# New places in the turn for side work, and a setup split over the first two turns

## The diff under test

The ticks of `PLAN` and `WHEN` get other values, and with them the order of the side work on each engine and the rotation of banks. TensorE and ScalarE leave out waits on a bank semaphore that a later wait on the same semaphore covers (`wait_taken`). In the beginning, 17 of 25 loads stay ahead of the first sequence's load and 8 go behind it, with a semaphore of their own; the decay tables (`lam`, and the scaling of `cT`) are made between the first two turns, in scratch of their own (`su`); the zero fill is 10, 30 and 32 transfers behind the loads of the first three sequences, where it was 36 and 36 behind those of two.

```diff
 PLAN = [
-    (ENDING, {"a1_0": 9, "a1_1": 6, "o1_0": 11, "o1_1": 14}),
-    (GLOBAL, {"a0_0": 42, "a0_1": 40, "o0_0": 43, "o0_1": 45}),
-    (BETWEEN, {"yT0": 0, "yT1": 4, "p1_0": 2, "p1_1": 5, "p1_2": 8, "p1_3": 10, "k1": 23, "q1_0": 24, "q1_1": 26, "q1_2": 26, "q1_3": 28}),
+    (ENDING, {"a1_0": 9, "a1_1": 6, "o1_0": 11, "o1_1": 13}),
+    (GLOBAL, {"a0_0": 42, "a0_1": 42, "o0_0": 43, "o0_1": 45}),
+    (BETWEEN, {"yT0": 0, "yT1": 4, "p1_0": 3, "p1_1": 5, "p1_2": 8, "p1_3": 10, "k1": 23, "q1_0": 24, "q1_1": 26, "q1_2": 26, "q1_3": 28}),
     (GATE, {"ffn0": 10, "ffn1": 13}),
-    (BACK, {"zT0": 22, "zT1": 21, "logit": 23, "count": 24}),
-    (RECUR, {"u0_0": 24, "u0_1": 24, "u1_0": 37, "u1_1": 36, "out0": 51, "out1": 57}),
-    (FRONT, {"xT0": 11, "xT1": 12, "p0_0": 20, "p0_1": 22, "p0_2": 25, "p0_3": 30, "had0": 30, "had1": 30, "k0": 46, "q0_0": 49, "q0_1": 49, "q0_2": 49, "q0_3": 52, "qT": 39}),
+    (BACK, {"zT0": 21, "zT1": 19, "logit": 23, "count": 24}),
+    (RECUR, {"u0_0": 23, "u0_1": 23, "u1_0": 37, "u1_1": 37, "out0": 53, "out1": 58}),
+    (FRONT, {"xT0": 16, "xT1": 15, "p0_0": 20, "p0_1": 22, "p0_2": 25, "p0_3": 30, "had0": 31, "had1": 31, "k0": 50, "q0_0": 51, "q0_1": 51, "q0_2": 51, "q0_3": 54, "qT": 38}),
 ]
...
 WHEN = {
-    "stats": 2, "normed": 9, "rstd": 5, "r1": 11, "xT0": 13, "xT1": 11, "p0_0": 20, "p0_1": 23, "p0_2": 26, "p0_3": 28,
-    "p1_0": 4, "p1_1": 5, "p1_2": 8, "p1_3": 11, "square0": 32, "square1": 11, "rope_half0": 31, "rope_half1": 11, "sums0": 36, "sums1": 13,
-    "turned0": 36, "turned1": 15, "rn0": 35, "rn1": 16, "scaled0": 37, "scaled1": 17, "hi0": 38, "hi1": 19, "low0": 42, "low1": 21,
-    "had0": 34, "had1": 34, "round": 36, "qT": 40, "k0": 47, "q0_0": 49, "q0_1": 49, "q0_2": 49, "q0_3": 55, "k1": 24,
+    "stats": 3, "normed": 9, "rstd": 5, "r1": 11, "xT0": 17, "xT1": 16, "p0_0": 20, "p0_1": 23, "p0_2": 26, "p0_3": 28,
+    "p1_0": 5, "p1_1": 5, "p1_2": 8, "p1_3": 11, "square0": 35, "square1": 11, "rope_half0": 34, "rope_half1": 11, "sums0": 39, "sums1": 13,
+    "turned0": 39, "turned1": 15, "rn0": 38, "rn1": 16, "scaled0": 43, "scaled1": 19, "hi0": 42, "hi1": 20, "low0": 45, "low1": 22,
+    "had0": 33, "had1": 35, "round": 38, "qT": 41, "k0": 48, "q0_0": 51, "q0_1": 51, "q0_2": 52, "q0_3": 58, "k1": 22,
...
-    "squares": 1, "yT0": 1, "yT1": 6, "a0_0": 42, "o0_0": 44, "o0_1": 46, "a1_0": 7, "o1_0": 12, "o1_1": 15, "x1": 16,
-    "rstd2": 16, "xn2": 19, "zT0": 23, "zT1": 22, "skip": 24, "logit": 24, "logit_exp": 24, "count": 25, "scatter": 27, "u0_0": 25,
-    "u0_sum": 28, "u0_scan": 33, "u0_turn": 33, "u0_hid": 34, "u1_0": 38, "u1_sum": 43, "u1_scan": 45, "u1_turn": 45, "u1_hid": 48, "out0": 54,
-    "out1": 56, "load_x": 3, "store_x1": 13, "load_x1": 16, "store_idx": 32, "store_s": 55, "r0": 18, "r1_": 23, "r2": 32, "r3": 7,
+    "squares": 1, "yT0": 1, "yT1": 6, "a0_0": 42, "o0_0": 44, "o0_1": 48, "a1_0": 8, "o1_0": 12, "o1_1": 15, "x1": 16,
+    "rstd2": 16, "xn2": 19, "zT0": 22, "zT1": 21, "skip": 24, "logit": 24, "logit_exp": 24, "count": 25, "scatter": 27, "u0_0": 24,
+    "u0_sum": 28, "u0_scan": 33, "u0_turn": 33, "u0_hid": 34, "u1_0": 38, "u1_sum": 42, "u1_scan": 44, "u1_turn": 44, "u1_hid": 47, "out0": 55,
+    "out1": 58, "load_x": 6, "store_x1": 11, "load_x1": 18, "store_idx": 32, "store_s": 54, "r0": 18, "r1_": 23, "r2": 30, "r3": 7,
     "O3": 4, "t3": 6,
 }
...
+        def wait_taken(eng, s, *names, then=None):
+
+            for name in names:
+                if then is not None and place(then) == place(name) and not later(name, then, s):
+                    continue
+                if not any(place(o) == place(name) and before(name, o, s) for o in names):
+                    eng.wait_ge(taken(name), taken_at(name, s))
...
-            for t in range(-2, 2):
+            turn(-2, 0)
+            if set_up_rest is not None:
+                set_up_rest()
+            for t in range(-1, 2):
                 turn(t, t % 2)
...
-                for n in range(part, (NSLOT + NTOK) // S, 2):
+                for n in range(*((0, 10), (10, 40), (40, (NSLOT + NTOK) // S))[part]):
...
-                if isinstance(s, int) and s < 2:
+                if isinstance(s, int) and s < 3:
                     if s == 0:
+                        rest_of_loads()
                         sp.wait_ge(setup_p, 1)
                     zero_slots(s)
```

More of the change, by code:

```diff
@@ L332, in build_program @@
         sc = sb("sc", [24, T])
+        su = sb("su", [24])
         (RSTD, M1, M2, R1, LN, RSTD2, SS2, R2, AMAX, QSC, QINV, MX, MX2, SE, PM, POS, EID, KEPT,
@@ L366, in build_program @@
         setup_v = sem("setup_v")
+        later_in = sem("later_in")
+        later_v = sem("later_v")
+        later_a = sem("later_a")
         setup_a = sem("setup_a")
@@ L493, in used, with before, later @@
             return not isinstance(s, int) or uses_before(name, s) > 0
+        def wait_taken(eng, s, *names, then=None):
[4 more added lines that the diff above has]
+                    eng.wait_ge(taken(name), taken_at(name, s))
+        def before(name, other, s):
+            if isinstance(s, int):
+                return taken_at(name, s) < taken_at(other, s)
+            return taken_at(name, NSEQ // 2) < taken_at(other, NSEQ // 2)
+        def later(name, then, s):
+            if isinstance(s, int):
+                return not used(then, s) or taken_at(name, s) > free_at(then, s)
+            return taken_at(name, NSEQ // 2) > free_at(then, NSEQ // 2)
         def alone(eng):
@@ L519, in merged, with pipeline @@
                     heads.remove(head)
-        def pipeline(eng, front, gating, attend_global, between, attend_local, ending, back, recur):
+        def pipeline(eng, front, gating, attend_global, between, attend_local, ending, back, recur, set_up_rest=None):
             def turn(t, b):
@@ L543, in build_program, with load_later @@
         block = ctx.enter_context(nc.Block())
-        N_LOAD = 25
-        V_ABS, V_ANGLE, V_NU, V_GAMMA, N_SETUP_V = 2, 23, 25, 52, 75
+        N_LOAD, N_LATER = 17, 8
+        V_ANGLE, V_ABS, N_SETUP_V = 21, 23, 41
+        V_NU, V_GAMMA, N_LATER_V = 2, 29, 34
         @block.sync
         def _(sp):
+            kxn = "(k p) n -> p k n"
             def load(dst, src):
                 sp.dma_start(dst, src).then_inc(setup_in, 16)
-            kxn = "(k p) n -> p k n"
+            def load_later(dst, src):
+                sp.dma_start(dst, src).then_inc(later_in, 16)
+            load(lru_raw[:, :, :], a["lru_logs"].rearrange("p (a k) -> p a k", a=2))
+            load(zT[:, 0, :], a["c_time"])
+            load(downT[0:LAT, :], a["downT"])
+            load(ups[0:LAT, 0:64], a["L0_attn_g_k_up"])
+            load(ups[0:LAT, 64:128], a["L0_attn_g_v_up"])
+            load(tmp[0][:, 0:KT, :], a["ffn_wT"].rearrange(kxn, p=P))
             load(ident[:, :], a["c_ident"])
[L555 to L558, removed]
             for b in range(2):
                 load(normw[:, b, :], a[f"norm{b + 1}T"])
+            load(small[:, :], a["c_small"])
+            load(upto[:, :], a["c_upto"])
             load(wqkv[0][:, :, 0:D], a["L0_attn_g_wq"].rearrange(kxn, p=P))
@@ L564, in _, with rest_of_loads @@
             load(wqkv[1][:, :, NQK:NQKV], a["L0_attn_l_wv"].rearrange(kxn, p=P))
[L565 to L578, removed]
+            load(rope[:, :, :, :, :], a["c_rope"].rearrange("p (a b t d) -> p a b t d", a=2, b=2, t=T))
+            load(had[:, :, :], a["c_had"].rearrange(kxn, p=P))
+            def rest_of_loads():
+                load_later(wo[0][:, :, :], a["L0_attn_g_wo"].rearrange(kxn, p=P))
+                load_later(wr[:, :, :], a["L1_ffn_Wr"].rearrange(kxn, p=P))
+                for c, n in enumerate(("re", "im")):
+                    load_later(bT[c][:, :, :], a[f"B_{n}T"].rearrange(kxn, p=P))
+                load_later(cT[0][:, :, :], a["C_reT"].rearrange(kxn, p=P))
+                load_later(cT[1][:, :, :], a["C_imT"].rearrange(kxn, p=P))
+                load_later(dskip[:, :], a["D_skip"].partition_broadcast(P))
+                load_later(wo[1][:, :, :], a["L0_attn_l_wo"].rearrange(kxn, p=P))
             def zero_slots(part):
-                for n in range(part, (NSLOT + NTOK) // S, 2):
+                for n in range(*((0, 10), (10, 40), (40, (NSLOT + NTOK) // S))[part]):
                     sp.dma_start(slots[n * S:(n + 1) * S, :].rearrange("(t p) d -> p t d", p=P),
@@ L730, in back @@
                 pb.start(s)
+                if not came(s):
+                    pool.wait_ge(later_in, 16 * N_LATER)
                 pool.wait_ge(xn2_ready.sem, xn2_ready.at(s))
@@ L868, in attend @@
                 yield LOCAL_AT * kind
-                for n in (2, 3):
-                    name = f"q{kind}_{n}"
-                    pe.wait_ge(taken(name), taken_at(name, s))
+                if not came(s) and kind == 0:
+                    pe.wait_ge(later_in, 16 * N_LATER)
+                wait_taken(pe, s, *[f"q{kind}_{n}" for n in (2, 3)])
```

(96 more changed lines are left out.)

## The program it belongs to

```python
x = hidden                                   # 32 sequences x 512 tokens x 256
xn = _layernorm(x, axis=-1)
s = _L0_attn_ref(xn, ...)                    # x + global latent attention, then + local attention (window 64)
g = _silu(_L0_ffn_ref(xn, ffn_weight))       # Hadamard product, 4-bit activations, ternary weights
x = x + s * g
xn = _layernorm(x, axis=-1)
s = _L1_attn_ref(xn, ...)                    # linear recurrence h = lambda * h + B x, then C h + D x
g = _silu(_L1_ffn_ref(xn, Wr, W1, W2))       # 8 experts, top 1, capacity 2560 rows each
x = x + s * g
```

## Baseline

| | |
|---|---|
| median of three runs | 5164.05 us |
| profiled execution | 5171.58 us, span 5169.8 us |
| TensorE busy | 4281.0 us (83%) |
| VectorE busy | 3140.9 us (61%) |
| ScalarE busy | 2334.1 us (45%) |
| GpSimd busy | 2294.5 us (44%) |
| mean granted TensorE clock | 0.898 of full speed |

### Its profile

One profiled execution on the slowest core, in us unless ns is written; L12 is line 12 of the kernel. 1 busy time (PEld: TensorE's weight loads), 2 busy tenths in 40 slices (PEclk: granted clock), 3 DMA queues, 4 the chain that ended last, 5 costly groups with the idle time before them and its releaser, 6 DMA issues. The chain is left out here.

```text
span 5169.8 us, 82599 instructions
## 1 busy us (share of the span) xinstructions
PE 4281.0 (83%) x25352; PEld 2470.2 (48%) x25352; DVE 3140.9 (61%) x5652; ACT 2334.1 (45%) x5098; POOL 2294.5 (44%) x2578
## 2 busy tenths in 40 slices
PE   4788887878787887888787887888876999999997
PEld 2444444444444444444444444444444666666665
DVE  4567676767666666767676766667663344343433
ACT  3555554445455454545444444545531333333333
POOL 1344444444444444444444444444452555555454
PEclk8898898888898898888888888889877999999999
DMA  9100000000000000000000000000002444444443
GB/s 289 56 21 26 26 22 22 26 22 22 22 25 27 22 22 22 30 22 24 24 22 22 21 22 30 22 22 22 26 21 74 142 121 133 122 116 131 119 123 81
DMA packets 238035, 279.64 MB, mean 54 GB/s; under 512 B 33549, under 2 KB 216911, under 8 KB 237520
## 3 DMA queue, kind: packets, MB, share of 16 engines
q1 hardware_dynamic: 202192, 197.48, 12.7%
q0 software_dynamic: 35328, 75.89, 5.5%
HBM read 167.43 MB, written 126.75 MB: 57 GB/s over the span
## 5 line engine op out<-in xcount | busy, mean ns | idle before, releaser
L1153 ACT ACTIVATE probs_all<-score 128x384 f32<-128x384 f32 (+2 forms) x2560 | 1127.2, 504 | 1343.4 <-PE score L882 1341.6
L715 POOL TENSOR_SCALAR_AFFINE_SELECT probs_all<-probs_all 128x512 f32<-128x512 f32 x1024 | 763.0, 745 | 1967.2 <-ACT probs_all L1153 1963.5
L909 PE MATMUL work<-probs_all,v_sb 128*32 128x192 f32 (+4 forms) x8192 | 705.4, 414 | 105.0 <-issue 94.4
L882 PE MATMUL score<-qT,kT 64*128 64x384 f16 (+2 forms) x2560 | 558.8, 366 | 214.6 <-ACT probs_all L1153 208.4
L882 PEld LDWEIGHTS score<-qT,kT 64*128 64x128 f16 x2560 | 152.9, 94 | 709.1 <-ACT probs_all L1153 438.8
L991 PE MATMUL work<-zT,bT 128*128 128x512 f32 x512 | 294.5, 728 | 142.1 <-DVE xT L1499 140.7
L722 POOL TENSOR_SCALAR_AFFINE_SELECT probs_all<-probs_all 128x512 f32<-128x512 f32 (+1 forms) x512 | 344.0, 672 | 66.2
L909 PEld LDWEIGHTS work<-probs_all,v_sb 128*32 128x32 f32 x8192 | 170.7, 113 | 332.4 <-issue 271.0
L834 PE MATMUL work<-wo,attnT 128*128 128x256 f32 x1024 | 287.2, 430 | 14.5 <-ACT xT L1185 12.8
L1068 PE MATMUL work<-ropetmps,probs_all 128*128 128x256 f32 x1280 | 281.4, 380 | 5.2 <-DVE probs_all L1742 2.9
L1068 PE MATMUL work<-qx,probs_all 128*128 128x256 f32 x1280 | 281.4, 380 | 4.8 <-DVE probs_all L1742 2.9
(11 more groups left out here) (261 smaller groups left out, 8519.3 us busy)
## 6 DMA issues: line engine op xcount, KB each, us to landing
slots<-zeros SPq DMA_DIRECT2D x72, 520.0 KB, 9.6
x_in<-in_x SPq DMA_DIRECT2D x32, 512.0 KB, 4.3
x<-in_x SPq DMA_DIRECT2D x32, 512.0 KB, 3.8
kept_x<-x SPq DMA_DIRECT2D x32, 512.0 KB, 2.9
kept_s<-s_out SPq DMA_DIRECT2D x32, 512.0 KB, 3.0
xn<-slots SPq DMA_DIRECT2D x20, 520.0 KB, 4.0
qk<-slots SPq DMA_DIRECT2D x20, 520.0 KB, 4.1
qT<-in_W SPq DMA_DIRECT2D x8, 1024.0 KB, 6.7
```

What stands on the lines that cost most here:

```text
L715: tri = pool.affine_select(out=pr[:, :, 0:P], in_=pr[:, :, 0:P], compare_op=ALU.is_ge, fill=0.0, base=0, pattern=[[0, GH], [1, P]], channe ...
L882: mm(score[c % 3][:, 0:heads * w].rearrange("p (h w) -> p h w", h=heads), kT[kind][rows_, kb, g // 2, :], qT[kind][rows_, at:at + heads, k ...
L909: last = mm(bank(name)[32 * j:32 * j + 32, kb * P:kb * P + w], v_sb[2 if kind else b][:, kb, 2 * (g // 2) + j % 2, :], pr[:, j, :], start= ...
L1153: f(pr[:, h0:h0 + 2 * heads - 1:2, :], score[chunk % 3][:, 0:heads * w].rearrange("p (h w) -> p h w", h=heads), ACT.Exp, scale=HD ** -0.5) ...
```

## A guess before measuring

The prediction took TensorE and the waits between it, VectorE and ScalarE to bound the kernel. It summed 5164 - 6 (beginning) - 46 (orders) = 5112 us, and forecast 5118 us, range 5060 to 5175.

## On the chip

Faster: a run takes 2.9% less time than it did.

The changed kernel takes 5011.78 us (median of 4 runs, 5007.29 to 5021.42), against 5164.76 us for the kernel before (median of 4 runs). The ratio is 0.9706, with a 95% interval of 0.9689 to 0.9723: 153 us less. The profiled execution has a span of 5005.4 us.

What follows compares the result with a forecast made beforehand.

Steps and rivals of the forecast that it cites:

- TensorE and its waits bound the kernel.: Whole kernel: TensorE and waits between it, VectorE and ScalarE bind 31 turns of some 119 us, 21 to 25 idle.
- The new bank of the second recurrence inputs frees about 2 us a turn.: TensorE's recurrence inputs: the first of the second ones leaves the second Hadamard half's bank, freeing about 2 us a turn.
- VectorE's later places for rotation, scaling and rounding hold back the query transposes: Query transposes: held back 1 us a turn more than the bank change frees, giving 5190 us; chance of slower 0.12.
- The attention transposes two places later free about 0.5 us.: TensorE's attention transposes: moving the second half's transpose two places later frees about 0.5 us a turn.
- The reading of the rounded activations and others cost about 1 us.: New waits in each turn, such as for rounded activations read one place earlier and written two later, return about 1 us.
- The sum of the orders, 1.5 us a turn and 46 us,: New orders of side work, acting in 31 turns: -1.5 us a turn, -46 us in all.
- The beginning, 12 us sooner, 6 us given back at ScalarE's wait, 6 us in all.: Kernel's start: first turn about 12 us sooner, ScalarE's wait for the decay chain returns some 6; about -6 us.
- The load of the second sequence was never waited for: Zero fill at the start: a shorter first part lets this load through, but VectorE had no wait at 93.74 us.

Runs made afterwards that it cites:

- the run in which no wait stood ahead of them: Later global query preparation block and new bank of the second recurrence inputs, both put on the kernel before: 5047.22 us against 5165.98 us, ratio 0.9773.

## Looking back

### Why the prediction was wrong

The forecast was 5118 us (its sum gave 5112), with 5060 to 5175 us as its range; the kernel took 5011.78. The direction was right; the gain was three times the forecast one. **The main cause of the measured gain is the new order of the side work**: all orders with the old beginning bring 5170.24 us to 5024.09 us, which is 146 of the 153 us. Half of that comes with one block, the preparation of the next global queries, together with GpSimd's half of its rotation and TensorE's transposes of its result: put later by itself it brings 5166.84 us to 5093.71 us. Together with the new bank of the second recurrence inputs it brings 5047.22 us.

The traces show where it acts. In one stretch of each turn VectorE's queue is full, and TensorE needs in turn the Hadamard product, the attention rows and the copy of their transposes from it. The table gives the time from VectorE's operation just ahead of its first reduction of the Hadamard product to the start of that copy, in the mean of the turns from 600 to 3600 us:

| what was changed | stretch, us | turn, us |
|---|---|---|
| nothing | 20.8 | 119.4 |
| beginning and trimmed waits | 20.8 | 119.3 |
| GpSimd's half of the rotation later | 21.1 | 119.9 |
| bank of the second recurrence inputs | 21.4 | 120.3 |
| that bank, first recurrence inputs earlier | 22.3 | 121.6 |
| query preparation block later | 18.8 | 117.2 |
| block, bank, first inputs and zT earlier | 18.5 | 117.4 |
| block and bank | 17.1 | 115.8 |
| all orders | 17.0 | 115.0 |
| the changed kernel | 17.0 | 114.7 |

The turn follows this stretch within about 1 us in every run; that is a correspondence in the traces, and no run changed the stretch alone. From before to after the stretch lost 5.0 us: the preparation's scaling (1.5 us) left it, the two operations on 2 elements, one of them beside GpSimd's product, became shorter by 3.0 us, and VectorE no longer pauses for the attention transposes (0.8 us). It got back 0.8 us in the operation just ahead, which grew from 0.68 to 1.5 us. The other 5.0 us of the preparation passed behind the attention rows but not behind the copy. How much of the 73 us belongs to VectorE's order, to GpSimd's product and to TensorE's own later transposes was not separated by a run.

- *"TensorE and its waits bound the kernel."* True as a description (21 to 25 us idle in a turn of 119), and misleading as a price list. From the Hadamard product to the attention rows VectorE worked without a pause for 18.9 us, and TensorE waited for it at three places (4.31, 0.17 and 3.24 us in one turn). Removing one of those waits moves it to the next place. That was shown: with the bank edit alone the wait before the recurrence inputs fell from 121.1 to 9.5 us in 3,000 us, 144 us of other waits (78.9 for ScalarE's copy of the attention output, 65.3 for the rounded activations) stood where 3.5 had been, and the kernel took 5186.82 us, 0.3% more.
- *"The new bank of the second recurrence inputs frees about 2 us a turn."* The mechanism was read rightly, and its worth depends on VectorE's order. Alone it cost 0.8 us a turn. Behind the later query preparation it gave 1.5 us a turn: VectorE had begun to wait for TensorE there (1.62 and 1.55 us in one turn), and with the bank edit these pauses are gone.
- *"VectorE's later places for rotation, scaling and rounding hold back the query transposes"*, named as the strongest way to a slower kernel. The block with rotation and scaling was the largest source of the gain that was found (73 us alone). TensorE's wait for VectorE before the key transposes did grow (to 15.1 us in 3,000 us), but that before the query transposes fell from 76.5 to 0.8 us: 42.1 us of it went with the block put later, the other 34.4 with the first recurrence inputs put earlier. This is the step that failed: the forecast priced the moved block by where it arrives and not by what it had stood in front of, and so put the gain from VectorE's order at nothing.
- *"The attention transposes two places later free about 0.5 us."* They freed nothing that can be seen: 79.8 us of wait in 3,000 us went there, and 89.7 us stand at the output projection that follows. Nor was it these places that moved the wait: with the query preparation put later and the attention transposes left where they were, it stood at the output projection as well (89.5 us), since the preparation then stands ahead of the copy that the projection reads.
- *"The reading of the rounded activations and others cost about 1 us."* It is 46.7 us in 26 turns against 3.5 in 25, so 1.7 us a turn. Sign and size were nearly right.
- *The sum of the orders, 1.5 us a turn and 46 us,* was 4.4 us a turn (119.4 to 115.0) and 146 us. That is the term of the sum that was mis-sized.
- *The beginning, 12 us sooner, 6 us given back at ScalarE's wait, 6 us in all.* The first sequence is read 13.2 us sooner (37.47 against 50.69 us). TensorE's scores then wait 6.1 us for ScalarE, which waits for the decay tables, and ScalarE's first exponentials start 10.5 us sooner (84.10 against 94.58 us): from the reading to the first scores the changed kernel needs 40.6 us, where it was 43.3. With the beginning and the trimmed waits alone the kernel took 11 us less (ratio 0.9977, interval 6 to 17 us). The right mechanism, priced at the lower edge of what was measured. The load of the second sequence was never waited for, as forecast.

A second mechanism makes some of these waits dearer, and the forecast left it out. In the kernel before TensorE waits 4.31 us until 1275.11 us, and its granted clock is 0.50 (1.2 GHz) from 1275 to 1278 us and 1.00 from 1279 to 1285 us. The matmuls of the recurrence inputs took 723 ns in the mean before, 604 ns in the run in which no wait stood ahead of them, and 753 ns in the run where the preparation alone was moved and the pause stayed. For the 16 of a turn that is 2.4 us between the last two, besides the wait. It is not all gain: in the run in which no wait stood there, the clock is 0.50 from 1240 to 1249 us, around the wait for the output projection. By an estimate from the busy time in 600 to 3600 us, TensorE is busy for 96.6 us a turn before and 95.8 after, so shorter matmuls are at most 0.8 of the 4.8 us, and the rest is idle time. Windows of 10 us around the recurrence inputs show it, first in the kernel before (granted clock 0.69), then with preparation and bank moved (1.00, that is 2.4 GHz throughout):

```profile
1272.30:1282.30 10.00, 7.02 (x30) 3.29 (x30) 9.79 (x14) 2.54 (x7) 6.20 (x8) 0.69 0.00 0
```

```profile
1224.00:1234.00 10.00, 10.00 (x65) 5.13 (x63) 9.69 (x18) 4.87 (x11) 8.86 (x10) 1.00 0.12 41
```

The Trainium skill, in "TensorE: Matmul & The Clock Gate", Part 1, has TensorE at 1.2 GHz when idle and at 2.4 GHz once it has been busy. The two windows agree.

### What to carry to other kernels

Where TensorE waits for the same engine at several places of a stretch, look at that engine's queue before pricing any one wait: if it has no pause, the stretch costs what stands in its queue ahead of the last thing that TensorE needs, and it shrinks by work that leaves the queue there or runs faster. Find that last thing first: here it was the copy of the transposed attention rows, and 5.0 of the 6.4 us of moved work stayed ahead of it. Price a moved block by what it stood in front of as well as by who waits for it at its new place, and expect edits not to add up: the same bank edit cost 0.3% while VectorE's queue was full and gave 0.8% once VectorE had pauses. Test such edits in pairs.

### What the runs showed of the hardware

An operation of VectorE on 2 elements of each partition took 3.44 us and ended with a product of GpSimd that had begun just after it. GpSimd's timeline of the kernel before:

```profile
1268.23 3.11 POOL L680 TENSOR_TENSOR ropetmps<-qk,rope 128x640 f32<-128x640 f32 x2
```

The operation ran from 1267.93 to 1271.37 us, the two products from 1268.23 to 1271.34. Over 3,000 us it took 2,107 ns in the mean before, 480 ns with GpSimd's half of the rotation put three ticks later, and 642 ns in the changed kernel. The Trainium skill, in "SBUF — State Buffer", "Who interferes with whom", says that a VectorE operation in a two-port mode and a GpSimd operation shut each other out, and that one with two inputs in SBUF does so with a GpSimd operation that reads SBUF. The runs agree with it: with the product put later, the collision moved to VectorE operations with two inputs in SBUF (one of 0.82 us took 2.08), the two products took 4.25 us and no longer 3.11, and the kernel took 5171.16 us against 5166.84. Here a collision that was only moved gained nothing. In the changed kernel the products (1213.66 to 1216.77 us) run beside VectorE operations with one input in PSUM and one in SBUF, and these keep their 0.68 us.

Each second turn is longer than its neighbour in both kernels, some 115 and 124 us before and 110 and 119 after; in the longer one TensorE shows, in one turn of the kernel before, 4.62 and 2.52 us of waits that no other engine ends. No run looked into it.
